# Perceiver cross-attention kernel: keys one group ahead at block heads, softmax factors spread by GpSimd and turned as four tiles, sums divided behind the turn, experts loaded behind attention

### What does this kernel compute?

```python
def _xattn(x, cond, mask, wq, bq, wk, bk, wv, bv, wo, bo):
    q = _w8a8_linear(x, wq, bq).reshape(B, N, H, D).transpose(0, 2, 1, 3)
    k = (cond @ wk.T + bk).reshape(B, L, H, D).transpose(0, 2, 1, 3)
    v = (cond @ wv.T + bv).reshape(B, L, H, D).transpose(0, 2, 1, 3)
    scores = jnp.einsum('bhnd,bhld->bhnl', q, k) * inv_sqrt_d + mask[:, None]
    attn = jax.nn.softmax(scores, axis=-1)
    o = jnp.einsum('bhnl,bhld->bhnd', attn, v)
    o = o.transpose(0, 2, 1, 3).reshape(B, N, C)
    return _w8a8_linear(o, wo, bo)     # N = 128, L = 12544, H = 16, D = 32, C = 512
...
x = x + _xattn(_layernorm(x), ctx_2048, mask, ...)
x = x + _gla(_layernorm(x), ...)       # gated linear attention, 8 heads
x = x + _ffn(_layernorm(x), ...)       # 16 experts, top 2 by gate; the kernel computes all 16
```

### What does the change do?

Four things are done together.

- In a block's list of groups the key group 0 of the last chunk is projected before value tile 7 of the chunk ahead of it; the split of that chunk and the placement of key pieces in the ring follow, and the ring has 12 pieces instead of 13.
- The factor is spread by four GpSimd copies into a tile of 128x512 (`spread`), each of 32 rows with every value repeated 32 times, and TensorE turns that tile with four 128x128 transposes. The turn is issued after the pair's second score and the apply, and VectorE rescales after it has masked both units.
- The row sums are inverted in a [128, 16] layout and multiplied in after the accumulator was turned, before the bias is added; `inv_l` is no longer turned, and the fold of the sums stands apart from the fold of the accumulator.
- All experts are loaded after the last apply; before, the first two were loaded after block 8 of 9 was applied, and two more after the last score.

```diff
--- before.py
+++ after.py
@@ -36,7 +36,7 @@
 COLS = 384
 TILES = 12
 V_SLOTS = 24
-K_PIECES = 13
+K_PIECES = 12
 PROB_SLOTS = 3
 COLUMNS = UNITS * HEADS
 
@@ -55,14 +55,14 @@
 
 
 RING = {(0, 0): (0, 1), (0, 1): (2, 1), (0, 2): (4, 1), (0, 3): (6, 1),
-        (1, 0): (8, 1), (1, 1): (0, 2), (1, 2): (1, 4), (1, 3): (3, 4),
-        (2, 0): (4, 1), (2, 1): (8, 1), (2, 2): (0, 3), (2, 3): (2, 5),
-        (3, 0): (5, 1), (3, 1): (9, 1), (3, 2): (1, 1), (3, 3): (4, 4),
-        (4, 0): (9, 1), (4, 1): (0, 1), (4, 2): (5, 2), (4, 3): (6, 2),
-        (5, 0): (2, 3), (5, 1): (4, 3), (5, 2): (1, 2), (5, 3): (0, 6),
-        (6, 0): (4, 1), (6, 1): (7, 1), (6, 2): (2, 1), (6, 3): (10, 1),
-        (7, 0): (0, 1), (7, 1): (7, 2), (7, 2): (8, 2), (7, 3): (5, 1),
-        (8, 0): (0, 1), (8, 1): (2, 1), (8, 2): (0, 1), (8, 3): (2, 1)}
+        (1, 0): (8, 1), (1, 1): (0, 2), (1, 2): (1, 5), (1, 3): (3, 2),
+        (2, 0): (4, 2), (2, 1): (9, 1), (2, 2): (2, 3), (2, 3): (0, 3),
+        (3, 0): (9, 1), (3, 1): (1, 1), (3, 2): (4, 1), (3, 3): (7, 1),
+        (4, 0): (0, 4), (4, 1): (1, 4), (4, 2): (2, 4), (4, 3): (3, 4),
+        (5, 0): (1, 1), (5, 1): (5, 1), (5, 2): (9, 1), (5, 3): (0, 4),
+        (6, 0): (7, 2), (6, 1): (2, 1), (6, 2): (6, 2), (6, 3): (1, 4),
+        (7, 0): (3, 1), (7, 1): (2, 4), (7, 2): (7, 1), (7, 3): (0, 1),
+        (8, 0): (3, 1), (8, 1): (5, 1), (8, 2): (0, 1), (8, 3): (2, 1)}
 
 
 def width_of(c):
@@ -100,8 +100,8 @@
 GROUPS = [(0, k) for k in range(6)] + [(1, k) for k in (0, 1, 4, 5, 6, 7, 2, 3)]
 for _s in range(1, BLOCKS - 1):
     _a, _b, _c = chunks_of(_s)
-    GROUPS += [(_a, k) for k in range(8)] + [(_b, k) for k in (0, 1, 4, 5, 6, 7)] + [(_c, k) for k in (0, 1)]\
-        + [(_b, 2), (_b, 3)] + [(_c, k) for k in (4, 5, 6, 7, 2, 3)]
+    GROUPS += [(_a, k) for k in range(8)] + [(_b, k) for k in (0, 1, 4, 5, 6)] + [(_c, 0), (_b, 7)]\
+        + [(_c, 1), (_b, 2), (_b, 3)] + [(_c, k) for k in (4, 5, 6, 7, 2, 3)]
 _a, _b = chunks_of(BLOCKS - 1)
 GROUPS += [(_a, k) for k in (0, 1, 4, 5, 6, 7)] + [(_b, k) for k in (0, 1, 4, 5, 6, 7)]\
     + [(_a, 2), (_b, 2), (_a, 3), (_b, 3)]
@@ -111,6 +111,14 @@
 
 def first_group(c):
     return PLACE[(c, 0)]
+
+
+
+SPLITS = {}
+for _c in range(2, NB):
+    for _k in range(CC):
+        _late = block_of(_c) < BLOCKS - 1 and _c == chunks_of(block_of(_c))[-1]
+        SPLITS.setdefault(first_group(_c) - (4, 3, 2, 2)[_k] if _late else first_group(_c) - 5 + _k, []).append((_c, _k))
 
 
 def groups_through(c):
@@ -166,7 +174,7 @@
         W_AT = BASE + 8032
         CTX_AT = W_AT + 32 * KiB
         K_AT = CTX_AT + 32 * KiB
-        WO_AT = K_AT + 2 * KiB * K_PIECES
+        WO_AT = K_AT + 2 * KiB * K_PIECES + 2 * KiB
         V_AT = WO_AT + 8 * KiB
         T_AT = V_AT + 2 * KiB * V_SLOTS
         S_AT = T_AT + 24 * KiB
@@ -182,7 +190,7 @@
         l_sum = at(BASE + 4864, "l_sum", [P, COLUMNS])
         factor = at(BASE + 5120, "factor", [P, COLUMNS])
         drop = at(BASE + 5376, "drop", [P, COLUMNS])
-        inv_l = at(BASE + 5632, "inv_l", [P, COLUMNS])
+        inv_l = at(BASE + 5632, "inv_l", [P, H])
         neg_max = [at(BASE + 5888 + 256 * i, f"neg_max{i}", [P, COLUMNS]) for i in range(2)]
         row_sum = [at(BASE + 6400 + 256 * i, f"row_sum{i}", [P, COLUMNS]) for i in range(2)]
         nm_raw = [at(BASE + 6912 + 128 * i, f"nm_raw{i}", [P, NI, 2 * HEADS]) for i in range(2)]
@@ -205,6 +213,7 @@
         probT = [at(T_AT + 12 * KiB * i, f"probT{i}", [P, HEADS, TILES, 2 * Q]) for i in range(2)]
         prob = [at(S_AT + 6 * KiB * i, f"prob{i}", [P, HEADS, COLS]) for i in range(PROB_SLOTS)]
         mask_sb = at(M_AT, "mask_sb", [P, NT, COLS])
+        spread = at(K_AT + 2 * KiB * K_PIECES, "spread", [P, G, HEADS, D])
         q_sb = at(Q_AT, "q_sb", [P, G, T])
 
 
@@ -308,6 +317,7 @@
         applied = sem("applied")
         drop_ready = sem("drop_ready")
         factor_ready = sem("factor_ready")
+        factor_spread = sem("factor_spread")
         factor_turned = sem("factor_turned")
         scaled = sem("scaled")
         folded = sem("folded")
@@ -315,7 +325,6 @@
         l_summed = sem("l_summed")
         sel_landed = sem("sel_landed")
         inv_ready = sem("inv_ready")
-        inv_turned = sem("inv_turned")
         o_ready = sem("o_ready")
 
         dve_chain = sem("dve_chain")
@@ -411,9 +420,6 @@
                                  w[e].rearrange("(c p) i -> p c i", p=P))\
                       .then_inc(expert_landed[e % EXPERT_SLOTS], 16)
 
-            sp.wait_ge(applied, PAIRS * (BLOCKS - 1))
-            for e in range(2):
-                load_expert(e)
             sp.wait_ge(projected, ALL_GROUPS)
             for where, what in ((bv_b, bv), (bo_b, bo), (bkg2_b, g_bkg2), (bg_b, g_bg), (ids_sb, expert_ids)):
                 sp.dma_start(where[:, :], what.partition_broadcast(P)).then_inc(tail_landed, 16)
@@ -422,11 +428,8 @@
                 sp.dma_start(where, what).then_inc(tail_landed, 16)
             for where, what in ((w_gv, g_wv), (w_gg, g_wg), (w_go, g_wo), (w_gq, g_wq), (w_gk, g_wk)):
                 sp.dma_start(where[:, :, :], what.rearrange("(c p) n -> p c n", p=P)).then_inc(gla_landed, 16)
-            sp.wait_ge(scored, HEADS * ALL_UNITS)
-            for e in range(2, 4):
-                load_expert(e)
             sp.wait_ge(applied, ALL_PAIRS)
-            for e in range(4, EXPERT_SLOTS):
+            for e in range(EXPERT_SLOTS):
                 load_expert(e)
             for e in range(EXPERT_SLOTS, E):
                 sp.wait_ge(down_done, e - EXPERT_SLOTS + 1)
@@ -490,22 +493,15 @@
                                                   start=True, stop=True, tile_position=(D * r, Q * i))
                     mm.then_inc(scored, 1)
 
-            def turn_columns(src, to):
-
-                for unit in range(UNITS):
-                    g, t = unit // NT, unit % NT
-                    for r in range(HEADS):
-                        n = HEADS * unit + r
-                        mm = nc.tensor.matmul(to[D * r:D * (r + 1), g * T + Q * t:g * T + Q * (t + 1)],
-                                              src[0:Q, n:n + 1].to_broadcast([Q, D]), ident[0:Q, 0:Q],
-                                              start=True, stop=True, tile_position=(0, D * r))
-                return mm
-
             def turn_factor(s):
-                pe.wait_ge(factor_ready, s + 1)
+
+                pe.wait_ge(factor_spread, NT * (s + 1))
                 if s >= 1:
                     pe.wait_ge(scaled, 2 * s)
-                turn_columns(factor, bank["a"]).then_inc(factor_turned, 1)
+                for g in range(G):
+                    tr = nc.tensor.transpose(bank["a"][:, g * T:(g + 1) * T],
+                                             spread[:, g, :, :].rearrange("p r d -> p (r d)"), ident[:, :])
+                tr.then_inc(factor_turned, 1)
 
             def apply(p):
                 s, g, half = p // PAIRS, p % PAIRS // 2, p % 2
@@ -567,14 +563,14 @@
             for p in range(ALL_PAIRS):
                 todo = range(groups_at(p), groups_at(p + 1) if p + 1 < ALL_PAIRS else ALL_GROUPS)
                 score(2 * p)
-                if p % PAIRS == 0 and p > 0:
-                    turn_factor(p // PAIRS - 1)
                 for n in todo[0:1]:
                     project(n, 0)
                     project(n, 1)
                 score(2 * p + 1)
                 if p >= 2:
                     apply(p - 2)
+                if p % PAIRS == 0 and p > 0:
+                    turn_factor(p // PAIRS - 1)
                 if p == WO_STEP + 3:
                     pe.wait_ge(wo_scale_ready, 1)
                     for k in range(CC):
@@ -591,22 +587,20 @@
                     project(n, 0)
                     project(n, 1)
 
+            apply(ALL_PAIRS - 2)
             turn_factor(BLOCKS - 1)
-            for p in range(ALL_PAIRS - 2, ALL_PAIRS):
-                apply(p)
+            apply(ALL_PAIRS - 1)
             pe.wait_ge(sel_landed, 16 * NI)
             pe.wait_ge(l_ready, BLOCKS)
             nc.tensor.matmul(bank["s0"][:, 0:COLUMNS], sel[:, :, :].rearrange("p i b -> p (i b)"), l_sum[:, :], start=True, stop=True)\
               .then_inc(l_summed, 1)
-            pe.wait_ge(inv_ready, 1)
-            turn_columns(inv_l, bank["s1"]).then_inc(inv_turned, 1)
 
             def stay_warm(n, b):
                 for _ in range(n):
                     nc.tensor.matmul(bank[b][:, :], woT[:, 0, 0:P], woT[:, 0, :], start=True, stop=True)
 
             pe.wait_ge(wo_kept, 2)
-            pe.wait_ge(o_ready, 1)
+            pe.wait_ge(folded, BLOCKS)
             for g in range(G):
                 tr = nc.tensor.transpose(bank["t0"][:, g * P:(g + 1) * P], acc[:, g, :], ident[:, :])
             tr.then_inc(pe_done, 1)
@@ -768,9 +762,8 @@
             def evict_and_split(n):
 
                 evict(n)
-                for c in range(2, NB):
-                    if 0 <= n - first_group(c) + 5 < CC:
```

(41 more changed lines are left out.)

### Where does the old version spend its time?

The page is one execution under the profiler, slowest core; times in us unless marked ns, Lnnn a source line. Parts: engine busy times, 40 slices in busy tenths (PEclk is TensorE's granted clock), DMA queues, the critical chain, the costliest instruction groups (busy, mean ns, idle before and its releaser), DMA issues.

```text
span 1003.9 us, 36328 instructions
## 1 busy us (share of the span) xinstructions
PE 947.2 (94%) x15619; PEld 681.7 (68%) x15619; DVE 753.9 (75%) x2013; ACT 583.5 (58%) x1556; POOL 199.6 (20%) x127
## 2 busy tenths in 40 slices
PE   4999999999999999999999999999999899588998
PEld 3777766777677776677676677777666575354886
DVE  5577657777777777767777777877789979756995
ACT  4265646664666466546656565556567655523874
POOL 5212202220222012201221121112111100001697
PEclk9999989999999999999999999999999989589999
DMA  8211211031112111211121111112111122950591
GB/s 214 91 45 44 33 46 44 4 74 44 45 44 34 45 44 46 32 44 44 46 32 44 44 52 27 44 45 57 21 44 45 23 77 86 306 190 1 170 357 49
DMA packets 85681, 69.73 MB, mean 69 GB/s; under 512 B 55424, under 2 KB 75792, under 8 KB 82064
## 3 DMA queue, kind: packets, MB, share of 16 engines
q1 hardware_dynamic: 85520, 67.42, 22.4%
HBM read 67.14 MB, written 0.26 MB: 67 GB/s over the span
## 4 chain that ended last, share of the span: by engine, by line
PE 77%; DVE 10%; POOL 4%; issue 4%; ACT 2%; SPq 1%; DMA 1%; POOLq 0%; DVEq 0%; ACTq 0%
PE bank_k L461 13%; PE bank_v L456 13%; PE bank_k L456 13%; PE bank_v L461 11%; PE bank_o L521 9%; PE bank_s L488 8%; POOL expert_lo L938 4%; DVE probT L1000 3%; DVE prob L989 3%; PE bank_s L710 2%; ACT prob L784 1%; PE bank_a L499 1%; PE bank_t L480 1%; PE bank_t L488 1%; DMA raw<-in_ctx_rest 1%
## 5 line engine op out<-in xcount | busy, mean ns | idle before, releaser
L784 ACT ACTIVATE prob<-prob,neg_max 128x384 f32<-128x384 f32 (+2 forms) x576 | 330.1, 576 | 253.4 <-DVE neg_max L1016 253.4
L989 DVE CUSTOM_DVE_ANT_0 prob<-bank_s,mask_sb,neg_max 128x384 f32<-128x384 f32 (+2 forms) x288 | 155.7, 578 | 174.8 <-PE bank_t L488 125.3
L911 POOL TENSOR_TENSOR c_lo<-raw,c_hi 128x512 fp32r<-128x512 f32 (+1 forms) x100 | 128.9, 1291 | 638.4 <-ACT c_hi L749 638.4
L1000 DVE STREAM_TRANSPOSE probT<-prob 128x1536 f32<-128x1536 f32 (+2 forms) x144 | 234.4, 1628 | 3.3 <-ACT prob L784 1.1
L989 DVE CUSTOM_DVE_ANT_0 prob<-bank_t,mask_sb,neg_max 128x384 f32<-128x384 f32 (+2 forms) x288 | 155.0, 575 | 0.0
L521 PEld LDWEIGHTS bank_o<-probT,v_ring 128*32 128x32 f32 x6272 | 95.3, 112 | 48.9 <-issue 41.0
L488 PE MATMUL bank_s<-k_ring,q_sb 32*32 32x384 f32 (+1 forms) x2048 | 112.4, 485 | 11.1 <-DVE nm_raw L989 5.6
L488 PE MATMUL bank_t<-k_ring,q_sb 32*32 32x384 f32 (+1 forms) x2048 | 115.6, 487 | 0.0
L521 PE MATMUL bank_o<-probT,v_ring 128*32 128x64 f32 x6272 | 107.5, 224 | 8.2 <-issue 5.9
L784 ACT ACTIVATION_READ_ACCUMULATOR prob<-prob,neg_max 128x1 f32 x576 | 109.0, 189 | 0.0
L456 PE MATMUL bank_k<-c_hi,wk_hi 128*128 128x512 f32 (+1 forms) x200 | 81.1, 405 | 14.9 <-POOL c_lo L911 14.9
(11 more groups left out here) (233 smaller groups left out, 1456.5 us busy)
## 6 DMA issues: line engine op xcount, KB each, us to landing
raw<-in_ctx_rest SPq DMA_DIRECT2D x24, 1024.0 KB, 5.0
expert<-in_wg SPq DMA_DIRECT2D x16, 512.0 KB, 5.1
expert<-in_wu SPq DMA_DIRECT2D x16, 512.0 KB, 6.2
expert<-in_wd SPq DMA_DIRECT2D x16, 512.0 KB, 7.5
mask_sb<-in_mask SPq DMA_DIRECT2D x112, 48.0 KB, 2.3
wk_nat<-in_wkT SPq DMA_DIRECT2D x4, 256.0 KB, 6.5
wv_nat<-in_wvT SPq DMA_DIRECT2D x1, 1024.0 KB, 5.5
wq_nat<-in_wq SPq DMA_DIRECT2D x4, 256.0 KB, 7.3
```

The costliest lines, as they stand in the source:

```text
L784: nc.scalar.activation(held, held, ACT.Exp, bias=neg_max[s % 2][:, n:n + 1], scale=-1.0, accum_out=row_sum[s % 2][:, n:n + 1]).then_inc(pr ...
L911: nc.gpsimd.tensor_tensor(c_lo[c % 2][:, cc, 0:w], raw[c % 2][:, cc, 0:w], c_hi[c % 2][:, cc, 0:w].bitcast(F32), ALU.subtract)\
L989: nc.vector.tensor_tensor_reduce(out=prob[u % PROB_SLOTS][:, r, 0:w], in0=ps_head[r][:, 0:w], in1=mask_sb[:, t, 0:w], scale=-1.0, scalar=n ...
L1000: nc.vector.transpose(probT[p % 2][:, :, 0:tiles_of(s), Q * (u % 2):Q * (u % 2 + 1)], prob[u % PROB_SLOTS][:, :, 0:cols_of(s)] .rearrange( ...
```

### What were the times without the change?

| what | value |
|---|---|
| three runs | 1004.17, 1005.93, 1005.69 us (median 1005.69) |
| the profiled execution | 1005.6 us, span 1003.9 us |
| TensorE busy, share of the span | 947.2 us, 94% |
| VectorE busy | 753.9 us, 75% |
| ScalarE busy | 583.5 us, 58% |
| GpSimd busy | 199.6 us, 20% |
| TensorE busy from 100 to 862 us | 740.85 of 762 us, granted clock 0.98 |
| TensorE busy from 862 to 880 us | 10.29 of 18 us, granted clock 0.50 |
| TensorE busy from 880 to 925 us | 38.95 of 45 us, granted clock 0.93 |
| DMA in slices of 2.5 us from 857.5 to 875 us | 346 to 400 GB/s |

### What did the forecast say?

TensorE was taken to set the pace between 100 and 862 us. Boundary savings of 17.6 us, less 2 for copy waits, plus 4 at the end of attention, gave 19.6 us: 986 us, range 978 to 997.

### What happened to the run time?

New time over old: 0.9691, so faster.

The changed kernel takes 974.49 us (median of four: 977.01, 974.00, 973.83, 974.98), against 1005.81 us for the kernel before in the same comparison: a ratio of 0.9691, 95% interval 0.9663 to 0.9718.

What follows compares the result with a forecast made beforehand.

Steps and rivals of the forecast that it cites:

- the keys: At seven block boundaries the first score's 0.8 us wait for the last key piece goes: 5.4 us off.
- the factor wait: At one block boundary TensorE's 3.4 us wait for the factor goes, as projection, score and apply precede the turn.
- the lengths: Factor turn at eight boundaries: four transposes (0.66 us) for 64 column matmuls (1.57 us), 0.9 us each, 7.3 in all.
- masked scores: Block boundaries: of 3.3 us waits for masked scores 1.5 come back, the rescale no longer preceding the second unit's masking.
- the copies: Four GpSimd copies per boundary, at most 1.28 us each, end 5.1 us after the factor: 2 us of waits in all.
- the rival for the inner boundaries: Experiments' rival, no chance given: idle ahead of the turn lowers the clock; about 982 us with columns behind the apply.
- A slower kernel through these copies: Copies of 2.5 us or more, some 5 us wait per boundary, eviction waits, expert loads: about 1012 us; slower 0.08.
- The end of attention: Last applies and division: stall and turn of the sums go, the spread gives some 3 us back; net 4 us.
- Dividing behind the turn: End of attention: the 1.93 us turn of the divided sums goes; dividing behind the turn saves little more.
- the 3.4 us stall: TensorE stalls 3.4 us inside the last applies with no releaser, while expert and gate loads fill the DMA queues.

### Why was the prediction wrong: the column turn was priced by its length alone?

The direction held, and so did the terms for the keys, the factor wait and the lengths, but the change made the kernel 31.3 us faster (1005.81 to 974.49 us) where 19.6 us was forecast. The main cause of the gain, and of the miss, is the turn of the factor. With the column turn put back at its old place, and the rescale ahead of the masking with it, the kernel took 990.47 us, 16.0 us more than with four transposes; for the same part 10.2 us had been counted (7.3 for the length, 3.4 for the factor wait, 1.5 for masked scores, less 2 for the copies). With the columns at the new place, behind an apply, it took 998.28 us, 23.8 us more, and that is the price of the form alone at that place.

**The step that failed** was the one that gave the turn 0.9 us at each of eight boundaries, 7.3 us in all: 1.57 us for 64 column matmuls against 0.66 us for four transposes. The difference in length is right, and a quiet block shrank from 97.2 to 95.5 us, just by it and the key wait. The step left out what comes with a burst of short matmuls:

- *The clock.* The granted clock was 0.57 from 128 to 136 us and 0.72 from 424 to 430 us, both right behind a turn; projection matmuls there took 0.63 instead of 0.39 us. That is 5.1 us of missing clock, 4.7 of it in work. In the four traces with four transposes (the changed kernel, and those with the old key order, the early loads and the old division) the clock was 1.00 from 129 to 780 us; in the four with columns it fell there in or behind two turns (the kernel before), four (columns behind the apply), one (columns at the old place) and one (the same with early loads). It could have been read ahead that clock was missing: from 100 to 862 us it was 0.98, and one to two per cent of 762 us is as much as the whole forecast for the turn.
- *Waits for "issue".* Of 4.7 us put down to it in the blocks before, 3.1 us went: 2.2 us in or right behind two of the turns and 0.9 us in an apply. The other 1.6 us are in the changed kernel too, put down to turned probabilities there. With columns right behind an apply TensorE waited 6.6 us inside five turns between 129 and 780 us, up to 1.6 us each, with the data there. A turn is 128 matmul records and 128 weight loads in 1.57 us; four transposes are 4 and 4. The Trainium skill ("Runtime: NRT & Kernel Launch", Instruction fetch mechanics) says that instructions are refilled in blocks of 256 by a DMA of the sequencer and that this is mostly hidden. The trace agrees that such a DMA moves blocks (two packets of the instruction queue, 0.03 MB, from 421 to 426 us), and TensorE stood for 1.27 us in that stretch. That a late block is what it waited for is argued from this, not shown.

**A second step failed beside it**: the factor wait at the eighth boundary was priced at its own 3.4 us. The clock fell about 1.7 us into that wait (1.00 until 801 us, 0.50 from 801.5 us, the turn at 803.0 us) and stayed low to 808.3 us, which cost some 2.5 us of work more. With the columns at the old place it fell in the same wait again, at 792.1 us ahead of a turn at 795.1 us. No run has this wait without what stands ahead of it, which is scores and an apply; in the kernel with columns behind the apply the clock fell there too, at 802 us, with no wait over 0.23 us, and in the changed kernel it did not. So the wait alone isn't shown to be the cause.

That idle time ahead of the turn is what lowers the clock was the rival for the inner boundaries. There it fell: with only the 0.78 us key waits put back the kernel took 979.83 us and the clock stayed at 1.00, and with the columns behind an apply, where no such wait is, four of six blocks from 223 to 805 us had a granted clock of 0.96 to 0.98. Whether it is the short matmuls, or they together with a wait near them, was not separated: in most cases a wait for issue of 0.5 to 1.6 us stood in the turn just before the clock fell, but at the first boundary of the kernel before the first matmul behind the turn was slow already (0.64 us) and the wait for issue came after it. There the 0.78 us key wait stood ahead of the scores and the turn; with columns at the old place and early loads together, a wait of 0.84 us for the factor stood ahead of the first turn, and the clock fell half a microsecond behind that turn. The Trainium skill ("TensorE: Matmul & The Clock Gate", Part 1) describes a gate that halves the array's clock by how busy TensorE has been lately. The two levels in these rows agree with it; here what came before a fall at an inner boundary was a burst of matmuls of 32 columns on 32x32 parts of the array, with waits of at most 1.6 us near it.

**The keys one group ahead**: forecast 5.4 us, measured 5.3 us when undone alone. Right.

**The factor wait of 3.4 us** at the eighth boundary is gone, as forecast. **The 1.5 us from masking ahead of the rescale** did not come: TensorE's waits for masked scores between the first and the last factor were 5.6 us and are 5.9 us.

**The GpSimd copies** were taken to cost 1.28 us each, from a subtraction with two inputs, and 2 us of waits in all. They took 0.61 us each, 2.62 us together, ended 2.6 us before they were wanted, and cost nothing inside the blocks; only at the very end TensorE waited 1.7 us for them. A slower kernel through these copies was thus never near. Its price of about 1012 us was also too low by its own terms: 5 us at eight boundaries are 40 us, and 1005.7 - 17.6 - 4 + 40 is 1024 us.

**The end of attention**: forecast 4 us, measured 5.7 us. Dividing behind the turn was taken to save little beyond the 1.93 us column turn; undone alone it put 2.8 us back on the chain, since a wait and a multiply went as well. The cause given for the 3.4 us stall, expert loads in the DMA queues, was half of it: with early loads alone the kernel took 974.11 us, the same as without, and there was no such stall; with early loads and columns together a wait of 3.65 us came back, and in the traces the stretch from the last factor to the residual add grew by 3.0 us (14.9 to 17.9). The two, 2.8 and 3.0, make up the 5.7 us.

In sum, the blocks gave 25.8 us where 15.6 had been counted for them. Clock in work (7.2, of which 4.7 behind turns and 2.5 behind the factor wait), waits for issue (3.1) and copies that cost nothing (2) come to 12.3 us more, and masked scores (1.5) and the one key wait that lies before the first factor (0.8) take part of that back: 15.6 + 12.3 - 1.5 - 0.8 = 25.6.

What stays open: the parts undone one by one give 16.0 + 5.3 - 0.4 + 4.0 = 24.9 us of the 31.3. Of the other 6.4 us, 3.0 can be the long stall, which only comes with two parts undone; the rest was not assigned, and each ratio is known to about 3 us either way. The new place of the last turn was never undone. Why the clock falls at some boundaries and not at others of the same form was not found: with the columns at the old place the first turn stood behind a wait of 0.85 us and the clock stayed at 1.00.

### What carries over to other kernels?

Price a burst of small matmuls not by its length but by the stretch behind it: ask the trace for granted clock and waits for issue in windows behind each such burst, and compare loud repeats of a block with quiet ones. Where a small operand has to be spread and turned, an idle engine can spread it and a few full-size transposes turn it; that was worth 23.8 us here at one and the same place, three times the difference in length, and 16.0 us against the old place, 4.3 us of waits for the factor included. Before adding up waits by name, match them one by one with the other trace: the same 1.13 us wait was called "issue" in one and `probT` in the other. A stall beside heavy loads may need two causes, so moving the loads pays only while the other cause is there.

### What did the runs show of the hardware that was not expected?

- TensorE's granted clock fell to half behind 64 matmuls of 32 columns on 32x32 tiles, at one boundary with no wait inside the burst and 0.78 us of waiting ahead of the scores before it (0.57 from 128 to 136 us), and stayed at 1.00 through idle gaps of 0.78 us alone.
- It also fell with no such burst near: 1.7 us into a wait of 3.4 us (0.50 from 801.5 us), and in another kernel behind scores and an apply with waits of at most 0.23 us (0.50 from 802.5 to 805.5 us).
- The same 64 matmuls cost 7.8 us more per kernel right behind 96 other short ones than between a score and a projection (998.28 against 990.47 us; the rescale stood at another place too).
- A GpSimd copy from 32 rows with every value repeated 32 times took 0.61 us for 32x512, and four in a row 2.62 us, about half as long for each as its 1.28 us for a 128x512 subtraction.
